# Where two sets of PSUM evictions run: the query bias adds ahead of a transpose, and the copy of the transposed queries on another engine

## The chip, the cores and the metric

The kernel runs on all 8 cores of one Trainium2 chip. Each core works on 2 of the 16 sequences, and the cores do not talk to each other. The metric is the device time of the slowest core in microseconds.

Engine names in the profile: PE is TensorE (PEld its weight loads), DVE is VectorE, ACT is ScalarE, POOL is GpSimd, SP is SyncE. Each of them works through its own list of instructions in order.

## The reference

One layer of attention with a separable softmax kernel, and one feed-forward block with ternary weights, each followed by an addition and a layer norm:

```
q, k, v = x @ Wq.T + bq, x @ Wk.T + bk, x @ Wv.T + bv      # 16 heads of 64
q_k = exp(q - max(q));  k_k = exp(k - max(k))              # max over the 64 of a head
kv    = einsum('bhsd,bhse->bhde', k_k, v);  k_sum = sum over s of k_k
denom = einsum('bhqd,bhd->bhq', q_k, k_sum) + 1e-6
y     = einsum('bhqd,bhde->bhqe', q_k, kv) / denom
x = layernorm(x + y @ Wo.T + bo)
x = layernorm(x + relu(x @ ternary(W1).T + b1) @ ternary(W2).T + b2)
```

x is 16 x 2048 x 1024 in fp32, W1 is 4096 x 1024.

## The kernel before

The program is written out by hand: a small class keeps one list of instructions for each engine, and each instruction carries the semaphore values that it waits for. The order in which the Python code emits instructions is the order in each engine's list. Every product is taken in bf16 with the operand split into a high and a low half (three matmuls for a product of two split operands, two where the weight is ternary).

The first phase (up to about 833 us) makes k, v, `kvacc` and the sums of k for both sequences, and quantizes W1 and W2. The second phase is the one that the change touches. It runs over 16 groups of two tiles of 128 tokens (8 groups a sequence), software-pipelined by one group. For each group the code emits, in this order:

- `emit_qproj`: 48 matmuls for tile 0 into PSUM banks p0 and p1, and 48 for tile 1 into p2 and p3 (L285 to L305, the last of a tile is L302).
- `emit_x1tr` for tile 1 of the previous group: TensorE transposes `x1` into p6 and p7 (L747), ScalarE writes the high half `x1Th` (L755), VectorE the low half `x1Tl` (L761).
- `emit_qb_evacs`: VectorE adds the bias and evicts both tiles' queries to `qb`, two instructions a tile (L680, L685).
- `emit_ffn` of the previous group: 32 blocks, each of 16 matmuls of 256 columns (L1003, L1013, the last L1008) into p0 or p1, two ScalarE evictions (L1017, L1020), a VectorE subtraction (L1024), and 8 matmuls into p4 to p7 (L954). The steps of the query softmax are injected between the blocks. At its end VectorE evicts p4 to p7 in four steps into `ot2` (L1036, L1041).
- `load_x_tile`, twice: the next group's x tiles are loaded, ScalarE writes their high half `xgh` (L262) and VectorE their low half `xgl` (L266).
- `emit_attn_rest`: for each of the two tiles, TensorE transposes the scaled queries `qs` into p4 and p5 (L829), ScalarE copies them to `qsT` (L839; it shares its memory with `qb`, and the profile calls it `qb`), TensorE multiplies by `kvacc` into p6 and p7 (L857, 16 instructions a tile in the profile), ScalarE writes the high half `yTh` (L868) and VectorE the low half `yTl` (L873). Then come 96 matmuls of the output projection (L894 to L915), their eviction, and the first layer norm.
- `emit_x1tr` for tile 0.

The timeline merges neighbouring instructions of one line that touch: a row with "x16" for L857 is the product of one tile.

The first block of the feed-forward writes p0 and so waits for `qb_evac[0]`, and for `x1T_rr[0]`, the first of the two low halves; its fifth weight block waits for the second:

```
                    w = (e_w1,
                         (sV, max(st2["h_evac"][cb], st2["x1T_rr"][par][0],
                                  st2["qb_evac"][0] if c < 2 else 0)),
                         (sS, st2["h_hi"][cb]))
                elif fc == 4:
                    w = ((sV, st2["x1T_rr"][par][1]),)
```

In the attention stage the transposes of a tile wait for the scaled queries and for the last readers of p4 or p5 on VectorE (`f4v`, `f5v`) and on ScalarE (`f4s`, `f5s`). The product with `kvacc` waits for the last VectorE reader of p6 or p7 (`f6v`, `f7v`), which is the second tile's `ot2` step, and for the copy of the transposed queries.

Group 0 has no feed-forward before it: there the query softmax of both tiles runs in one piece, and `emit_seq_boundary(1)` (three VectorE copies of `kvacc` out of PSUM, L435 to L439, a transpose L451 and a copy L455) is emitted between `emit_qproj` and `emit_qb_evacs`.

Of the kernel before, what the change touches and what calls it, by code (L numbers as in the profile page):

```python
# [9 lines left out]
AF = mybir.ActivationFunctionType  # L10
AX = mybir.AxisListType
OP = AluOpType
# [11 lines left out]
TG = 2  # L24
# [36 lines left out]
def build_program(p2_groups=NG):  # L61
# [84 lines left out]
    sT = mksem("sT")  # L146
    sV = mksem("sV")
    sS = mksem("sS")
    sG = mksem("sG")
# [29 lines left out]
    def ev(eng, sem, fn, waits=()):  # L179
        es = ENG_SEM.get(eng)  # L180
        if es is not None:
            assert sem is es, f"{eng} ops must inc their engine sem"
            sw = (es, es.n)
            sch.op(eng, fn, waits=waits, inc=sem, inc_n=1, self_wait=sw)
        else:
            sch.op(eng, fn, waits=waits, inc=sem, inc_n=1)
        sem.n += 1
        return sem.n
# [11 lines left out]
    for bsrc, bdst in ((bkd, bk_r), (bvd, bv_r)):  # L200
# [4 lines left out]
                waits=(eB,))  # L205
# [193 lines left out]
    e_kvz = [0, 0]  # L399
# [63 lines left out]
    for si in range(NSEQ):  # L463
        for i in range(NT):
# [23 lines left out]
            if pend_kv is not None:  # L488
# [5 lines left out]
                op0=OP.mult, op1=OP.add),  # L494
                waits=((sT, max(e_kp, e_kvmm_kb[kb])),))
            ev_kevac = ev("vector", sV, lambda e, kb=kb: e.scalar_tensor_tensor(
                kkern[kb][:, 512:1024], p1[:, 0:512], 1.0, bk_r[:, 512:1024],
                op0=OP.mult, op1=OP.add))
# [15 lines left out]
                waits=((sT, max(e_vpmm, e_kvmm_kb[kb])), (sG, e_gconst)))  # L514
# [22 lines left out]
    for g in reversed(p1_guards):  # L537
# [29 lines left out]
    st2 = {  # L567
        "r1_evac": [ev_kevac, ev_vevac],
        "qb_evac": [0, 0],
        "qp_mm": [0, 0],  # L570
        "qb_free": [eS1, eS1],
        "ffnout_evac": 0,
        "h_evac": [0, 0],
        "h_hi": [0, 0],
        "w1_free": [eT1, eT1, eT1],
# [32 lines left out]
        waits=(eB, (sT, eT1), (sV, eV1), (sS, eS1), (sG, eG1),  # L608
               e_scr_all[0], e_scr_all[1], e_ksum_out[1], (sGAM, 16)))
    e_bias_q = eB  # L610
# [54 lines left out]
    qpb = [(p0, p1), (p2, p3)]  # L665

    def emit_qproj(si, gi):
        for ti in range(TG):
            bp = (gi * TG + ti) % 4
            pa, pb_ = qpb[ti]  # L670
            e_qp = proj3(bp, wq_h, wq_l, pa, pb_,
                         ((sV, max(xg_state["split"][bp],
                                   st2["r1_evac"][ti])),),
                         set_tfree=True)
            st2["qp_mm"][ti] = e_qp

    def emit_qb_evacs():
        for ti in range(TG):
            pa, pb_ = qpb[ti]
            silent("vector", lambda e, ti=ti, pa=pa: e.scalar_tensor_tensor(  # L680
                qb[ti][:, 0:512], pa[:, 0:512], 1.0, bq_r[:, 0:512],
                op0=OP.mult, op1=OP.add),
                waits=((sT, st2["qp_mm"][ti]), e_bias_q))
            st2["qb_evac"][ti] = ev("vector", sV, lambda e, ti=ti, pb_=pb_:
                                    e.scalar_tensor_tensor(  # L685
                qb[ti][:, 512:1024], pb_[:, 0:512], 1.0, bq_r[:, 512:1024],
                op0=OP.mult, op1=OP.add))
# [125 lines left out]
    def emit_attn_rest(si, gi):  # L813
        par = gi % 2
        e_yv = [0, 0]
        for ti in range(TG):
            e_qsT_r = [0, 0]
            for rr in range(2):
                bankQ = p4 if rr == 0 else p5
                fv = "f4v" if rr == 0 else "f5v"  # L820
                fs = "f4s" if rr == 0 else "f5s"
                e_tr = 0
                for j in range(4):
                    c = rr * 4 + j
                    w = ()
                    if j == 0:
                        w = ((sV, max(st2["qsc"][ti], st2[fv])),
                             (sS, st2[fs]))
                    fn = (lambda e, c=c, j=j, ti=ti, bankQ=bankQ: e.transpose(  # L829
                        bankQ[:, j * 128:(j + 1) * 128],  # L830
                        qs[ti][:, c * 128:(c + 1) * 128], ident[:]))
                    if j == 3:
                        e_tr = ev("tensor", sT, fn, waits=w)
                    else:
                        silent("tensor", fn, waits=w)
                if rr == 1:
                    st2["qs_free"][ti] = e_tr
                e_qsT_r[rr] = ev("scalar", sS, lambda e, rr=rr, ti=ti,
                                 bankQ=bankQ: e.activation(  # L839
                    qsT[ti][:, rr * 4:(rr + 1) * 4, :].rearrange(  # L840
                        "p a b -> p (a b)"), bankQ[:, 0:512], AF.Identity),
                    waits=((sT, max(e_tr, st2["qsT_free"][ti])),))
                st2[fs] = e_qsT_r[rr]
            e_yev_s = 0
            e_yev_v = 0
            for rr in range(2):
                bankY = p6 if rr == 0 else p7
                fv = "f6v" if rr == 0 else "f7v"
                e_ymm = 0
                for j in range(4):  # L850
                    pr = rr * 4 + j
                    w = ()
                    if j == 0:
                        w = ((sV, st2[fv]), (sG, e_kvz[si]),
                             (sS, e_qsT_r[rr]))
                    fn = (lambda e, pr=pr, j=j, ti=ti, si=si, bankY=bankY:
                          e.matmul(  # L857
                        bankY[:, j * 128:(j + 1) * 128],
                        kvacc[si][:, pr * 129:pr * 129 + 128],
                        qsT[ti][:, pr, :], start=True, stop=True))  # L860
                    if j == 3:
                        e_ymm = ev("tensor", sT, fn, waits=w)
                    else:
                        silent("tensor", fn, waits=w)
                if rr == 1:
                    st2["qsT_free"][ti] = e_ymm
                e_yev_s = ev("scalar", sS, lambda e, rr=rr, ti=ti, bankY=bankY:
                             e.activation(  # L868
                    yTh[ti][:, rr * 4:(rr + 1) * 4, :].rearrange(
                        "p a b -> p (a b)"), bankY[:, 0:512], AF.Identity),  # L870
                    waits=((sT, max(e_ymm, st2["yT_free"][ti])), (sS, e_yev_s)))
                e_yev_v = ev("vector", sV, lambda e, rr=rr, ti=ti, bankY=bankY:
                             e.scalar_tensor_tensor(  # L873
                    yTl[ti][:, rr * 4:(rr + 1) * 4, :].rearrange(
                        "p a b -> p (a b)"),
                    bankY[:, 0:512], 1.0,
                    yTh[ti][:, rr * 4:(rr + 1) * 4, :].rearrange(
                        "p a b -> p (a b)"),
                    op0=OP.mult, op1=OP.subtract), waits=((sS, e_yev_s),))
                st2[fv] = e_yev_v  # L880
            e_yv[ti] = e_yev_v
# [223 lines left out]
    for idx, (si, gi) in enumerate(groups):  # L1105
        if gi == 0:
            st2["ksrep_dma"] = dma_in(sKS, lambda e, si=si: e.dma_start(
                out=ksrep[:],
                in_=ksum_hbm[si, :][None, :].broadcast_to([128, D])),
                waits=(e_ksum_out[si], (sV, st2["ksrep_free"])))  # L1110
        if idx == 0:
            load_xt(si, gi, 0)
            load_xt(si, gi, 1)
        emit_qproj(si, gi)
        if idx == 0:
            emit_seq_boundary(1)
            st2["f4v"] = ev_kvevac
            st2["f5v"] = ev_kvevac
            st2["f6v"] = ev_kvevac
            st2["f7v"] = e_kr_last  # L1120
        if pend is not None:
            emit_x1tr(pend[0], pend[1], tis=(1,))
            emit_qb_evacs()
            inj2 = (mk_ln2_injector(pprev[0], pprev[1], pprev_r2)
                    if pprev is not None else None)

            def inject(c, si=si, gi=gi, inj2=inj2):
                emit_qchain_tile(si, gi, c)
                if inj2 is not None:
                    inj2(c)  # L1130
            emit_ffn(pend[0], pend[1], inject=inject)
            pprev = pend
            pprev_r2 = tuple(st2["r2_ev"])
        else:
            emit_qb_evacs()
            for cc in (2, 3, 4, 10, 11, 12):
                emit_qchain_tile(si, gi, cc)
        if idx + 1 < len(groups):
            nsi, ngi = groups[idx + 1]
            load_x_tile(nsi, ngi * TG + 0)  # L1140
            load_x_tile(nsi, ngi * TG + 1)
        emit_attn_rest(si, gi)
        if idx + 1 < len(groups):
            nsi, ngi = groups[idx + 1]
            load_xt(nsi, ngi, 0)
            load_xt(nsi, ngi, 1)
        emit_x1tr(si, gi, tis=(0,))
        pend = (si, gi)
# [86 lines left out]
```

How the kernel before makes its waits and increments, by code:

```python
    def replay(self, name, e):  # L41
        seen = {}
        for fn, waits, inc, inc_n, self_wait in self.ops[name]:
            allw = waits if self_wait is None else (waits + (self_wait,))
            for sem, val in allw:
                if val <= 0 or seen.get(id(sem), -1) >= val:
                    continue
                e.wait_ge(sem.h, val)
                seen[id(sem)] = val
            ins = fn(e)
            if inc is not None:
                ins.then_inc(inc.h, inc_n)
```

## Time and profile before

| | before |
|---|---|
| median of 3 runs | 3608.76 us (3608.67 to 3609.65) |
| the profiled execution, slowest core | 3608.77 us |
| span of that core, first to last instruction | 3607.2 us |
| spans of the 8 cores | 3597.1 to 3607.2 us |
| TensorE matmul busy | 3344.3 us, 93% of the span |
| VectorE busy | 1333.8 us, 37% |
| ScalarE busy | 951.7 us, 26% |
| mean granted TensorE clock | 0.979 |

Busy shares are averages over both phases. A row of a timeline has the start, the time taken (of all merged instructions together), the engine, the line and the operation; in brackets stands how long the engine had been idle and what it waited for. In a list of waits the columns are the total, the number of times and the longest. "PEclk" is the granted clock of TensorE, where 1.00 is 2.4 GHz.

### The profile page before, as it was taken

The numbers are of one execution on the slowest core, as the hardware profiler recorded it, in microseconds if no ns is written. First come the engines' busy times: TensorE is split into PE (matmuls) and PEld (weight loads), VectorE is DVE, ScalarE is ACT, GpSimd is POOL, SyncE is SP. The second block draws the span as 40 slices with busy tenths as digits, with TensorE's granted clock in tenths as the row PEclk, the third lists the DMA queues.
The fourth block names the chain that finished last, engine by engine and source line by source line (L and its number), as shares of the span: only waits on it lengthen the run. The fifth ranks groups of instructions, "written<-read, shape, count | busy, mean of one in ns | idle before, by whom it ended". The sixth has DMA issues, their size and how long they took to land.

```text
span 3607.2 us, 53930 instructions; the slowest of 8 cores (3597.1 to 3607.2 us)
## 1 busy us (share of the span) xinstructions
PE 3344.3 (93%) x19971; PEld 1998.5 (55%) x19971; DVE 1333.8 (37%) x1871; ACT 951.7 (26%) x1665; POOL 121.0 (3%) x253
## 2 busy tenths in 40 slices
PE   3999989997999999999999999999999999999987
PEld 1445435454656565656565656555565656565655
DVE  4655366663323333232323242323232323323221
ACT  2110000001223232323232332323232323232332
POOL 0000010000000000000000000000000000000000
PEclk9999989998999999999999999999999999999999
DMA  5553155552425242525252424333343424242424
GB/s 180 154 164 121 60 175 163 164 152 76 132 79 157 75 159 78 165 70 168 70 161 75 148 95 140 108 120 115 108 132 91 147 79 157 77 159 76 158 77 132
DMA packets 247424, 443.44 MB, mean 123 GB/s; under 512 B 22640, under 2 KB 88192, under 8 KB 247168
## 3 DMA queue, kind: packets, MB, share of 16 engines
q1 hardware_dynamic: 226688, 370.24, 33.4%
q0 software_dynamic: 20480, 69.75, 5.7%
q8 instruction: 165, 2.70, 0.3%
q14 instruction: 91, 0.75, 0.1%
HBM read 406.34 MB, written 33.56 MB: 122 GB/s over the span
## 4 chain that ended last, share of the span: by engine, by line
PE 80%; DVE 8%; ACT 4%; DMA 4%; issue 2%; DVEq 0%; ACTq 0%; POOL 0%; SPq 0%; POOLq 0%
PE p L954 21%; PE p L1003 11%; PE p L1013 10%; PE p L285 4%; PE p L291 4%; PE p L288 4%; PE p L297 4%; PE p L294 4%; PE p L305 3%; DMA wsl<-w1r 2%; PE p L857 2%; PE p L897 2%; PE p L906 2%; PE p L900 2%; PE p L903 2%
## 5 line engine op out<-in xcount | busy, mean ns | idle before, releaser
L1003 PE MATMUL p<-x1Th,w1s 128*128 128x256 bf16 x4096 | 947.1, 277 | 57.4 <-DVE qb L685 56.0
L1013 PE MATMUL p<-x1Tl,w1s 128*128 128x256 bf16 x3584 | 832.8, 277 | 0.0
L1024 DVE SCALAR_TENSOR_TENSOR hl<-h,hh 128x256 bf16<-128x256 f32 x512 | 217.8, 425 | 1241.0 <-ACT h L1020 1232.6
L954 PE MATMUL p<-w2s,hh 128*128 128x512 bf16 x2048 | 609.0, 379 | 26.4 <-DVE hl L1024 26.2
L954 PE MATMUL p<-w2s,hl 128*128 128x512 bf16 x2048 | 609.0, 379 | 0.0
L1017 ACT ACTIVATE hh<-p,b_c 128x256 bf16<-128x256 f32 x512 | 243.8, 476 | 1060.9 <-PE p L1008 1055.1
L1003 PEld LDWEIGHTS p<-x1Th,w1s 128*128 128x128 bf16 x4096 | 407.4, 99 | 165.9 <-issue 61.8
L1013 PEld LDWEIGHTS p<-x1Tl,w1s 128*128 128x128 bf16 x3584 | 356.5, 99 | 97.2
L954 PEld LDWEIGHTS p<-w2s,hl 128*128 128x128 bf16 x2048 | 200.2, 98 | 241.8
L954 PEld LDWEIGHTS p<-w2s,hh 128*128 128x128 bf16 x2048 | 196.4, 98 | 175.4 <-issue 44.3
L1020 ACT ACTIVATE h<-p,b_c 128x256 f32<-128x256 f32 x512 | 243.8, 476 | 49.2 <-ACT hh L1017 2.6
L508 ACT ACTIVATE kkern<-kkern 128x1024 f32<-128x1024 f32 x32 | 33.9, 1058 | 628.9 <-DVE kkern L503 628.9
L285 PE MATMUL p<-wk_h,xgh 128*128 128x512 bf16 x256 | 98.4, 385 | 70.1 <-DVE wk_l L231 53.8
L1008 PE MATMUL p<-x1Tl,w1s 128*128 128x256 bf16 x512 | 141.3, 276 | 0.0
L786 ACT ACTIVATE qs<-x,lnt 128x1024 f32<-128x1024 f32 x32 | 36.8, 1151 | 337.7 <-DVE lnt L782 337.7
L761 DVE SCALAR_TENSOR_TENSOR x1Tl<-p,x1Th 128x512 bf16<-128x512 f32 x64 | 44.3, 692 | 214.2 <-ACT x1Th L755 210.8
L329 DVE TENSOR_REDUCE absps<-wsl 128x1 f32<-128x1024 f32 x64 | 78.1, 1220 | 95.2 <-DMA wsl<-w1r 59.7
L288 PE MATMUL p<-wk_h,xgh 128*128 128x512 bf16 x256 | 98.5, 385 | 0.0
L291 PE MATMUL p<-wk_l,xgh 128*128 128x512 bf16 x256 | 98.3, 384 | 0.0
L297 PE MATMUL p<-wk_h,xgl 128*128 128x512 bf16 x256 | 98.0, 383 | 0.0
L294 PE MATMUL p<-wk_l,xgh 128*128 128x512 bf16 x256 | 98.0, 383 | 0.0
L285 PE MATMUL p<-wv_h,xgh 128*128 128x512 bf16 x256 | 97.0, 379 | 0.0
(155 smaller groups left out, 4313.8 us busy)
## 6 DMA issues: line engine op xcount, KB each, us to landing
w1s<-w1q SPq DMA_DIRECT2D x467, 256.0 KB, 3.0
w2s<-w2q SPq DMA_DIRECT2D x467, 256.0 KB, 2.6
xg<-xfm SPq DMA_DIRECT2D x64, 512.0 KB, 6.8
wsl<-w1r SPq DMA_DIRECT2D x64, 512.0 KB, 4.5
wsl<-w2r SPq DMA_DIRECT2D x64, 512.0 KB, 4.3
xt<-xtm SPq DMA_DIRECT2D x32, 512.0 KB, 3.5
out<-ot POOLq DMA_DIRECT2D x32, 512.0 KB, 4.6
w1s<-w1q POOLq DMA_DIRECT2D x45, 256.0 KB, 3.1
```

The lines of the kernel that those rows point to most:

```text
L285: silent("tensor", lambda e, c=c, st=st, bp=bp, wh=wh, pa=pa: e.matmul(pa[:, 0:512], xgh[bp][:, c, :], wh[:, c, 0:512], start=st, stop=Fal ...
L288: silent("tensor", lambda e, c=c, st=st, bp=bp, wh=wh, pb_=pb_: e.matmul(pb_[:, 0:512], xgh[bp][:, c, :], wh[:, c, 512:1024], start=st, st ...
L291: silent("tensor", lambda e, c=c, bp=bp, wl=wl, pa=pa: e.matmul(pa[:, 0:512], xgh[bp][:, c, :], wl[:, c, 0:512], start=False, stop=False))
L294: silent("tensor", lambda e, c=c, bp=bp, wl=wl, pb_=pb_: e.matmul(pb_[:, 0:512], xgh[bp][:, c, :], wl[:, c, 512:1024], start=False, stop=F ...
L297: silent("tensor", lambda e, c=c, sp=sp, bp=bp, wh=wh, pa=pa: e.matmul(pa[:, 0:512], xgl[bp][:, c, :], wh[:, c, 0:512], start=False, stop=sp))
L954: stf=stf, spf=spf: e.matmul(PB[4 + 2 * ti + nci][:, 0:512], hbuf[:, ti * 128:(ti + 1) * 128], w2s[wb][:, nci * 512:(nci + 1) * 512], star ...
L1003: e.matmul(hp[:, 0:TG * 128], w1s[wb][:, fc, :], x1Th[par][:, fc, :], start=(fc == 0), stop=False), waits=w)
L1008: par=par, hp=hp: e.matmul(hp[:, 0:TG * 128], w1s[wb][:, fc, :], x1Tl[par][:, fc, :], start=False, stop=True))
L1013: hp=hp: e.matmul(hp[:, 0:TG * 128], w1s[wb][:, fc, :], x1Tl[par][:, fc, :], start=False, stop=False))
L1017: e_hi = ev("scalar", sS, lambda e, c=c, cb=cb, hp=hp: e.activation(hh[cb][:], hp[:, 0:TG * 128], AF.Relu, bias=b1_c[:, c:c + 1]), waits=( ...
L1020: e_h32 = ev("scalar", sS, lambda e, c=c, cb=cb, hp=hp: e.activation(h32[cb][:], hp[:, 0:TG * 128], AF.Relu, bias=b1_c[:, c:c + 1]))
L1024: e.scalar_tensor_tensor(hl[cb][:], h32[cb][:], 1.0, hh[cb][:], op0=OP.mult, op1=OP.subtract), waits=((sS, e_h32),))
```

## The change

Two edits, both in the second phase.

1. The query evictions (L680, L685) are emitted inside `emit_qproj`, each tile's right after its 48 matmuls. `emit_qb_evacs` and the table `qp_mm` go away. In VectorE's list they now stand ahead of the `x1Tl` instructions of tile 1 (and in group 0 ahead of `emit_seq_boundary(1)`).
2. The copy of the transposed queries from PSUM to `qsT` (L839) is issued on VectorE as `tensor_copy`, not on ScalarE as an Identity activation. The semaphores of the readers follow.

```diff
@@ emit_qproj
                          set_tfree=True)
-            st2["qp_mm"][ti] = e_qp
-
-    def emit_qb_evacs():
-        for ti in range(TG):
-            pa, pb_ = qpb[ti]
             silent("vector", lambda e, ti=ti, pa=pa: e.scalar_tensor_tensor(
                 qb[ti][:, 0:512], pa[:, 0:512], 1.0, bq_r[:, 0:512],
-                op0=OP.mult, op1=OP.add),
-                waits=((sT, st2["qp_mm"][ti]), e_bias_q))
+                op0=OP.mult, op1=OP.add), waits=((sT, e_qp), e_bias_q))
@@ emit_attn_rest
-                e_qsT_r[rr] = ev("scalar", sS, lambda e, rr=rr, ti=ti,
-                                 bankQ=bankQ: e.activation(
+                e_qsT_r[rr] = ev("vector", sV, lambda e, rr=rr, ti=ti,
+                                 bankQ=bankQ: e.tensor_copy(
                     qsT[ti][:, rr * 4:(rr + 1) * 4, :].rearrange(
-                        "p a b -> p (a b)"), bankQ[:, 0:512], AF.Identity),
+                        "p a b -> p (a b)"), bankQ[:, 0:512]),
                     waits=((sT, max(e_tr, st2["qsT_free"][ti])),))
-                st2[fs] = e_qsT_r[rr]
+                st2[fv] = e_qsT_r[rr]
@@ emit_attn_rest, product with kvacc
-                        w = ((sV, st2[fv]), (sG, e_kvz[si]),
-                             (sS, e_qsT_r[rr]))
+                        w = ((sV, max(st2[fv], e_qsT_r[rr])),
+                             (sG, e_kvz[si]))
@@ the loop over groups, both branches
-            emit_qb_evacs()
```

## Rows read from the trace of the kernel before

**Rows 1.** The page's busy times: engine, us (share of the span), instructions.
```profile
PE 3344.3 (93%) x19971; PEld 1998.5 (55%) x19971; DVE 1333.8 (37%) x1871; ACT 951.7 (26%) x1665; POOL 121.0 (3%) x253
```

**Rows 2.** Waits of TensorE from 860 to 3600 us.
```profile
PE p L1003 <- DVE qb L685: 56.0, 15, 4.1
PE p L829 <- DVE ot L1041: 28.1, 15, 1.9
```

**Rows 3.** Timeline around the feed-forward start after 2106 us, all engines.
```profile
2106.06 0.38 PE L297 MATMUL p<-wq_h,xgl 128*128 128x512 bf16 x1
...
2106.28 0.38 PE L302 MATMUL p<-wq_h,xgl 128*128 128x512 bf16 x1
...
2107.24 1.29 ACT L755 ACTIVATE x1Th<-p 128x512 bf16<-128x512 f32 x2 [11.52 <-PE p L747]
2108.01 1.49 DVE L761 SCALAR_TENSOR_TENSOR x1Tl<-p,x1Th 128x512 bf16<-128x512 f32 x2 [11.32 <-ACT x1Th L755]
...
2110.40 0.69 DVE L685 SCALAR_TENSOR_TENSOR qb<-p,bq_r 128x512 f32<-128x512 f32 x1
...
2111.24 0.27 PE L1003 MATMUL p<-x1Th,w1s 128*128 128x256 bf16 x1 [3.71 <-DVE qb L685]
...
2111.35 0.27 PE L1013 MATMUL p<-x1Tl,w1s 128*128 128x256 bf16 x1
```

**Rows 4.** Timeline around the attention start after 2053 us, all engines.
```profile
2053.11 0.59 PE L954 MATMUL p<-w2s,hl 128*128 128x512 bf16 x2
...
2053.95 0.69 DVE L1036 SCALAR_TENSOR_TENSOR ot<-p,x 128x512 f32<-128x512 f32 x1 [2.38 <-PE p L954]
...
2055.59 1.06 PE L829 MATMUL p<-ident,qs 128*128 128x128 f32 x8 [1.88 <-DVE ot L1041]
...
2056.34 0.69 DVE L1041 SCALAR_TENSOR_TENSOR ot<-p,x 128x512 f32<-128x512 f32 x1
2056.36 1.29 ACT L839 ACTIVATE qb<-p 128x512 f32<-128x512 f32 x2 [2.94 <-PE p L829]
2057.14 2.55 DVE L266 SCALAR_TENSOR_TENSOR xgl<-xg,xgh 128x1024 bf16<-128x1024 f32 x2
...
2057.28 3.45 PE L857 MATMUL p<-qb,kv 128*128 128x128 f32 x16 [0.63 <-DVE ot L1041]
2059.18 0.60 ACT L868 ACTIVATE yTh<-p 128x512 bf16<-128x512 f32 x1 [1.53 <-PE p L857]
2059.95 0.69 DVE L873 SCALAR_TENSOR_TENSOR yTl<-p,yTh 128x512 bf16<-128x512 f32 x1 [0.26 <-ACT yTh L868]
...
2060.89 0.60 ACT L868 ACTIVATE yTh<-p 128x512 bf16<-128x512 f32 x1 [1.11 <-PE p L857]
...
2062.32 2.02 PE L857 MATMUL p<-qb,kv 128*128 128x128 f32 x16 [0.51 <-ACT qb L839]
...
2064.18 0.38 PE L894 MATMUL p<-wo_h,yTh 128*128 128x512 bf16 x1
```

**Rows 5.** Timeline of TensorE at another group's attention start.
```profile
1886.05 2.02 PE L857 MATMUL p<-qb,kv 128*128 128x128 f32 x16 [0.63 <-DVE ot L1041]
...
1891.52 0.38 PE L894 MATMUL p<-wo_h,yTh 128*128 128x512 bf16 x1
```

**Rows 6.** Stretches: length, matmul time (count), granted clock, DMA share, GB/s.
```profile
1197.80:1200.80 3.00, 3.00 (x16) 0.50 0.14 51
...
2112.20:2115.60 3.40, 3.40 (x18) 0.50 0.07 11
```

**Rows 7.** Timeline of VectorE: copies of fp32 out of PSUM.
```profile
813.12 0.56 DVE L435 COPY kv<-p 128x387 f32<-128x387 f32 x1
...
814.45 0.43 DVE L439 COPY kv<-p 128x258 f32<-128x258 f32 x1
```

**Rows 8.** Timeline of group 0's attention start, all engines.
```profile
852.68 3.66 PE L857 MATMUL p<-qb,kv 128*128 128x128 f32 x16 [4.91 <-ACT qb L839]
...
854.35 2.55 DVE L266 SCALAR_TENSOR_TENSOR xgl<-xg,xgh 128x1024 bf16<-128x1024 f32 x2
```

More of the change, by code:

```diff
@@ L569, in build_program @@
         "qb_evac": [0, 0],
-        "qp_mm": [0, 0],
         "qb_free": [eS1, eS1],
@@ L1134, in build_program @@
         else:
-            emit_qb_evacs()
             for cc in (2, 3, 4, 10, 11, 12):
```

## The prediction

> **What bounds the kernel now.** I read the page's shares first. TensorE is busy 93% of the span, so time is won or lost only where TensorE stands still or runs at its lower clock [rows 1]. Then I read TensorE's own waits in the second phase. Two of them lie where the change works, and both come once in each of the 16 groups of that phase: at the start of the feed-forward it waits for the last query eviction on VectorE, 56.0 us in 15 waits (3.7 each), and at the start of the attention for the `ot2` evictions on VectorE, 28.1 us in 15 [rows 2]. Then I read the two places in order of time.
>
> Feed-forward start: the last query matmul starts at 2106.28 and takes 0.38. TensorE goes on with the x1 transposes until 2107.53 and is then idle for 3.71. The chain is ScalarE's first high half (2107.24), VectorE's two low halves (2108.01 to 2109.50), and behind them, in VectorE's order, `qb[0]`, which ends at 2111.09 with the matmul at 2111.24 [rows 3].
>
> Attention start: VectorE evicts `ot2` in four steps from 2053.95 to 2057.03 and then makes the low halves of the next two x tiles, 2.55 us. ScalarE is free meanwhile, and copies the transposed queries at 2056.36, as soon as they are there. So the first product with `kvacc` (Y0) starts at 2057.28, the second tile's (Y1) at 2062.32 and the output projection at 2064.18 [rows 4]. Those are 6.90 us from Y0 to the projection. In a group where the clock did not fall they are 5.47 [rows 5].
>
> The clock: a stretch that is full of matmuls runs at 0.50 of 2.4 GHz right after the 3.71 us pause [rows 6]. I asked for that stretch in all 15 feed-forward starts, and it read 0.50 in each. At the attention start it is 0.50 in 5 of the 15 groups that have an `ot2` eviction; the first of the five stands in [rows 6]. What TensorE did before: 1.88 us idle, 1.06 of transposes, 0.63 idle [rows 4]. A stretch of 3.4 us at half the clock, full of work, loses 1.7.
>
> **Part 1: the query evictions go ahead of the x1 transposes.** Nothing is added, four VectorE instructions of 0.69 us are moved. Those of tile 0 now run while TensorE projects tile 1, behind low halves that are long done, so they cost nothing. That cover is 48 matmuls at 0.22 apiece [rows 3], 10 us; without it they would cost the 1.6 us that they cost now. Those of tile 1 wait for the last query matmul, which ends at 2106.66. The lag from a matmul's end to VectorE is 0.25 (2053.70 to 2053.95 in [rows 4]), so they start at 2106.91 and, at 0.80 apiece with the gap between instructions, let the next one start at 2108.50. What stands behind that new wait on VectorE are the two low halves of x1, and TensorE waits for those: they start at 2108.50 in place of 2108.01. The first ends at 2109.19. The first feed-forward matmul needs no more than that, since `qb[0]` is long out, and starts 0.15 later, at 2109.34 instead of 2111.24. The second low half ends at 2109.99 and is needed only from the fifth weight block on, after eight matmuls at 0.11 (2111.24 to 2111.35), at about 2110.2, so it is just in time. Won: 1.90 us at each of 15 starts, 28.5.
>
> The pause that is left is 1.81 us, from 2107.53 to 2109.34. It is shorter than the 1.88 and 0.63 that brought the lower clock in only 5 of 15 groups, and far from the 3.71 that brought it in all. I take it that the clock holds: 15 × 1.7 = 25.5 us. Ends for this term: 0 if it falls as before, 25.5 if never; 17 if it falls as often as at the attention start. Part 1 gives −54.0 us.
>
> **Part 2: the copy of the transposed queries goes from ScalarE to VectorE.** Four evictions a group. What one costs on VectorE: copies of 387 and 258 fp32 elements out of PSUM took 0.56 and 0.43 [rows 7], 1.0 ns an element on top of 0.17, so 0.69 for 512, against 0.60 on ScalarE (half of the 1.29 for two). The duration is not the point; the queue is. The loop issues the next tiles' low halves before the attention stage, so on VectorE the new copy stands behind all four `ot2` steps and both of these. They end at 2059.69. The copy of the first half runs from 2059.79 to 2060.48, and with a lag of 0.2 (0.15 and 0.25 in [rows 3, 4]) Y0 starts at 2060.68 instead of 2057.28: **+3.40**. ScalarE, which had covered this by running beside VectorE, is idle there.
>
> Then the second tile. Its copy stands behind the first tile's last `yTl`, which starts 0.77 after ScalarE's `yTh` (2059.18 to 2059.95), so at 2061.66 counted from the second `yTh`. It ends at 2062.35; the copy takes until 2063.14, and Y1 starts at 2063.34 instead of 2062.32: **+1.02**. The order before had this copy on ScalarE beside the `yTl`. Together 4.42 us a group, the same at either clock, as the steps between Y0 and the `yTl` are not touched. The output projection that follows is unbroken TensorE work, so nothing takes it back. 14 groups (1 to 14) × 4.42 = 61.9 us.
>
> The clock again: TensorE now does 1.06 us of transposes between pauses of 1.88 and about 4.0. The second alone is longer than the 3.71 that always brought the fall. So I expect the lower clock in all of these groups. It was there in 4 of the 14 already; the other 10 pay 6.90 − 5.47 = 1.43 each, 14.3 us. Ends: 0, and 14.3 plus a second slow stretch in each of 15 groups (there is one more pause, ahead of Y1), 15 × 1.7 = 25.5 on top.
>
> The last group has no next tiles: its copy starts at 2057.14 on this clock face and ends at 2057.83, Y0 is 0.75 late, Y1 1.02 more, 1.8 in all. Group 0 has no feed-forward before it: Y0 at 852.68 waits for ScalarE, and VectorE's low halves end only at 856.90 [rows 8], so Y0 comes at about 857.9, 5.2 late, and about 0.8 more at Y1 (the `yTl` ahead are themselves late there). Also, the `kvacc` copies of the second sequence (0.56, 0.56, 0.43) now stand behind the evictions of tile 1, while two evictions leave that place; that is about 1.0 us late. Group 0: +7.0.
>
> On ScalarE four activations a group go away. It was waiting there, so this gives nothing. No DMA is added or moved, and the issue order on the DMA queues stays.
>
> **The sum.** −54.0 + 61.9 + 14.3 + 1.8 + 7.0 = +31.0 us. The profiled execution took 3608.77, which is the median of the runs (3608.76) as well: 3608.8 + 31.0 = **3640 us**, 0.9% slower.
>
> **The rivals.** *The clock still falls at the feed-forward start.* For it: at the attention start barely more idle time brought it in 5 of 15. Against: 1.81 is the only pause there. Price 25.5: 3665 if always, 3648 if in 5 of 15.
>
> *A second slow stretch at the attention start.* For it: two pauses follow each other with little work between. Against: Y0 and eight transposes lie between them. Price up to 25.5: 3665.
>
> *The copy runs at twice the rate.* Then 512 elements take 0.17 + 0.26 = 0.43, 0.26 less in both places of 15 groups, 8 us: 3632. The two copies of [rows 7] speak against it, as each further element costs a full nanosecond. The Trainium skill, page "VectorE: DVE Perf Modes", section "The perf-mode tier table (the rule you actually need)", allows `tensor_copy` up to twice the rate from any PSUM source, and a later section of the page takes that back for fp32. By the first statement the sum would be 3632, by the second it stays.
>
> *Faster: the next tiles' low halves do not hold up the copy.* If VectorE had done both of them by the time the `ot2` steps end, for instance in the 2.38 us in which it waits for TensorE [rows 4], 2.65 us a group (with their gaps) would drop out, 14 × 2.65 = 37, and with a pause hardly longer than today's the 14.3 for the clock go too: 31 − 37 − 14 = −20, 3589. It decides as soon as the attention delay falls under (54.0 − 8.8)/14 = 3.2 us a group. Against it: the order of issue on one engine, low halves last, which the rows show.
>
> *No difference that can be told.* Gain and loss cancel, with some of the low halves out of the way.
>
> **How the numbers follow.** A difference of about 0.2% (7 us) can be told from no change. Chances: forecast 0.63 (its own range 3628 to 3652), clock falls at the feed-forward start 0.12, second slow stretch 0.10, copy at double rate 0.04, faster 0.06, no difference 0.05. The range 3622 to 3667 holds all cases of a slower kernel and leaves out the last two and the tails. So faster 0.06, same 0.05, slower 0.89.
>
> **What would show it.** In the changed profile the copy is a VectorE COPY of 128x512 at 0.69 that starts 0.1 after the x tiles' low half; TensorE's wait for `qb` at the feed-forward start is gone, and a wait of 1.8 for the x1 low half has its place (27 us in 15); TensorE's waits for the new copy are about 4.0 us and 1 to 2 us a group; the clock is 1.00 after the feed-forward start and 0.50 after the attention start in every group. From the start of the last feed-forward matmul block to the output projection a group is 4.4 to 5.9 longer. The prediction is wrong if the copy runs ahead of the low halves, or if the lower clock stays at the feed-forward start.

## The result

The changed kernel takes 3643.75 us in the median of ten executions, against 3609.7 for the kernel before in the same comparison. Some executions of any kernel here run with a die's cores at a visibly lower clock; the ratio, and all times and ratios below, are of the others, which took 3640.1 to 3644.3 us here. The ratio is 1.0091, with a 95% interval from 1.0079 to 1.0103: 0.9% slower. The forecast was 3640, or 1.0086. The profiled execution took 3640.11 us, 31.3 more than the one of before; the forecast sum was 31.0.

### The profile after

The page's busy times. TensorE does the same work, VectorE has 64 instructions more and ScalarE 64 fewer than in [rows 1]:

```profile
PE 3346.8 (92%) x19971; PEld 2010.5 (55%) x19971; DVE 1378.0 (38%) x1935; ACT 913.4 (25%) x1601; POOL 121.1 (3%) x253
```

TensorE's waits from 860 to 3640 us, to be read against [rows 2]. Line numbers have moved: L996 is the old L1003, L822 the old L829, L850 the old L857, L832 the copy of the transposed queries.

```profile
PE p L850 <- DVE qb L832: 76.8, 31, 4.1
PE p L822 <- DVE ot L1034: 28.5, 15, 2.2
PE p L996 <- DVE x1Tl L754: 26.9, 16, 1.7
```

The 56.0 us ahead of the feed-forward are gone, and a wait of half that size has their place, for x1's low half. The wait for `ot2` is as it was. New, and larger than what was won, are 76.8 us in which the product with `kvacc` waits for the copy.

The timeline around a feed-forward start, which answers to [rows 3]:

```profile
2125.78 0.38 PE L302 MATMUL p<-wq_h,xgl 128*128 128x512 bf16 x1
...
2126.34 0.69 DVE L674 SCALAR_TENSOR_TENSOR qb<-p,bq_r 128x512 f32<-128x512 f32 x1 [8.83 <-PE p L302]
2126.75 1.29 ACT L748 ACTIVATE x1Th<-p 128x512 bf16<-128x512 f32 x2 [11.80 <-PE p L740]
2127.14 0.69 DVE L678 SCALAR_TENSOR_TENSOR qb<-p,bq_r 128x512 f32<-128x512 f32 x1
2127.93 1.49 DVE L754 SCALAR_TENSOR_TENSOR x1Tl<-p,x1Th 128x512 bf16<-128x512 f32 x2
2128.77 0.27 PE L996 MATMUL p<-x1Th,w1s 128*128 128x256 bf16 x1 [1.73 <-DVE x1Tl L754]
```

Tile 1's two evictions run ahead of x1's low halves, the first low half ends at 2128.62, and the feed-forward starts 0.15 later. The pause is 1.73 us where it was 3.71.

The timeline around an attention start, which answers to [rows 4]:

```profile
2070.48 1.06 PE L822 MATMUL p<-ident,qs 128*128 128x128 f32 x8 [1.88 <-DVE ot L1034]
...
2072.03 2.55 DVE L266 SCALAR_TENSOR_TENSOR xgl<-xg,xgh 128x1024 bf16<-128x1024 f32 x2
2074.68 1.49 DVE L832 COPY qb<-p 128x512 f32<-128x512 f32 x2
2075.52 3.75 PE L850 MATMUL p<-qb,kv 128*128 128x128 f32 x16 [3.98 <-DVE qb L832]
2077.72 0.60 ACT L861 ACTIVATE yTh<-p 128x512 bf16<-128x512 f32 x1 [8.48 <-PE p L850]
...
2080.20 0.69 DVE L866 SCALAR_TENSOR_TENSOR yTl<-p,yTh 128x512 bf16<-128x512 f32 x1 [1.01 <-ACT yTh L861]
2080.99 1.49 DVE L832 COPY qb<-p 128x512 f32<-128x512 f32 x2
2081.83 2.02 PE L850 MATMUL p<-qb,kv 128*128 128x128 f32 x16 [1.32 <-DVE qb L832]
...
2083.69 0.38 PE L887 MATMUL p<-wo_h,yTh 128*128 128x512 bf16 x1
```

The transposed queries are in PSUM after 2071.5, and VectorE takes them up at 2074.68, right behind the two x low halves. ScalarE's row says that it had been idle for 8.48 us. The second copy stands right behind the first tile's last `yTl`.

Three stretches (length, matmul time, granted clock, DMA share, GB/s), to be read against [rows 6]. The first stands right after that feed-forward start, the second behind the start of that group's first product, the third at the start of the first product of the last group:

```profile
2129.30:2134.30 5.00, 4.70 (x37) 1.00 0.21 52
```

```profile
2075.60:2078.60 3.00, 3.00 (x14) 0.50 0.00 0
```

```profile
3462.70:3465.70 3.00, 2.96 (x14) 0.50 0.67 225
```

After the feed-forward start the clock is 1.00 in 15 of 15 groups, where before it was 0.50 in 15 of 15. At the attention start it is 0.50 (once 0.51) in 15 of 15, where before it was 0.50 in 5. The last group, which has no x tiles, has its fall too; the slow stretch is there half as long as in the others, 3.4 us against 6.8.

### The profile page after: what moved, and what is told of

It reads as the page before. It is cut to its first block, busy times and chain, and to the rows that moved or that the text cites. A ratio compares the mean times of both kernels' runs of the same rounds, so it can differ in the third digit from the quotient of the medians.

```text
span 3638.6 us, 53913 instructions; the slowest of 8 cores (3627.1 to 3638.6 us)
## 1 busy us (share of the span) xinstructions
PE 3346.8 (92%) x19971; PEld 2010.5 (55%) x19971; DVE 1378.0 (38%) x1935; ACT 913.4 (25%) x1601; POOL 121.1 (3%) x253
## 4 chain that ended last, share of the span: by engine, by line
PE 80%; DVE 9%; DMA 4%; ACT 3%; issue 2%; DVEq 0%; ACTq 0%; POOL 0%; SPq 0%; POOLq 0%
PE p L947 22%; PE p L996 11%; PE p L1006 10%; PE p L285 4%; PE p L288 4%; PE p L291 4%; PE p L294 4%; PE p L297 4%; PE p L305 3%; PE p L850 3%; DMA wsl<-w1r 2%; PE p L896 2%; PE p L890 2%; PE p L899 2%; PE p L893 2%
## 5 line engine op out<-in xcount | busy, mean ns | idle before, releaser
L996 PE MATMUL p<-x1Th,w1s 128*128 128x256 bf16 x4096 | 923.3, 273 | 27.4 <-DVE x1Tl L754 26.9
L1006 PE MATMUL p<-x1Tl,w1s 128*128 128x256 bf16 x3584 | 812.2, 273 | 0.0
L996 PEld LDWEIGHTS p<-x1Th,w1s 128*128 128x128 bf16 x4096 | 401.2, 98 | 129.6 <-issue 32.0
L850 PE MATMUL p<-qb,kv 128*128 128x128 f32 x512 | 91.8, 353 | 87.0 <-DVE qb L832 87.0
L1001 PE MATMUL p<-x1Tl,w1s 128*128 128x256 bf16 x512 | 139.7, 273 | 0.0
L850 PEld LDWEIGHTS p<-qb,kv 128*128 128x128 f32 x512 | 85.2, 260 | 94.3 <-issue 94.3
```

The lines of the kernel that those rows point to most:

```text
L850: e.matmul(bankY[:, j * 128:(j + 1) * 128], kvacc[si][:, pr * 129:pr * 129 + 128], qsT[ti][:, pr, :], start=True, stop=True))
L996: e.matmul(hp[:, 0:TG * 128], w1s[wb][:, fc, :], x1Th[par][:, fc, :], start=(fc == 0), stop=False), waits=w)
L1006: hp=hp: e.matmul(hp[:, 0:TG * 128], w1s[wb][:, fc, :], x1Tl[par][:, fc, :], start=False, stop=False))
```

## The experiments

The first edit is called part 1 below, the second part 2. A "slow stretch" is one in which TensorE's granted clock is 0.50.

### Part 1 alone (e1_part1)

```diff
@@ emit_attn_rest, against the changed kernel
-                e_qsT_r[rr] = ev("vector", sV, lambda e, rr=rr, ti=ti,
-                                 bankQ=bankQ: e.tensor_copy(
+                e_qsT_r[rr] = ev("scalar", sS, lambda e, rr=rr, ti=ti,
+                                 bankQ=bankQ: e.activation(
...
-                st2[fv] = e_qsT_r[rr]
+                st2[fs] = e_qsT_r[rr]
```

> The first edit alone: query evictions inside the query projection, copy of the transposed queries still on ScalarE. Theory (stall and clock): 15 feed-forward starts each win 1.90 us of waiting and 1.7 us of half-clock work, 54.0 us in all: 3555, with the clock at 1.00 after every feed-forward start and a TensorE wait of about 1.8 us there. Rival 1 (the clock still falls there): 28.5 us won, 3580. Rival 2 (the tile 1 evictions ahead of the x1 low halves cost as much as the early ones of tile 0 give): within 7 us of 3609.

Ratio to the kernel before 0.9845 (0.9816 to 0.9873), 3552.6 to 3556.7 us. TensorE's waits, and the stretch after a feed-forward start:

```profile
PE p L822 <- DVE ot L1034: 28.5, 15, 2.2
PE p L996 <- DVE x1Tl L754: 26.9, 16, 1.7
```

```profile
1076.90:1081.90 5.00, 4.70 (x37) 1.00 0.15 52
```

The clock is 1.00 in all 15 such stretches, and on the other seven cores as well. The theory gave 3555 and holds; 3580, the price with the clock's fall kept, is far outside.

### Part 2 alone (e2_part2)

The reverse: the evictions stay in `emit_qb_evacs`, the copy goes to VectorE.

```diff
@@ emit_attn_rest, against the kernel before
-                e_qsT_r[rr] = ev("scalar", sS, lambda e, rr=rr, ti=ti,
-                                 bankQ=bankQ: e.activation(
+                e_qsT_r[rr] = ev("vector", sV, lambda e, rr=rr, ti=ti,
+                                 bankQ=bankQ: e.tensor_copy(
...
-                st2[fs] = e_qsT_r[rr]
+                st2[fv] = e_qsT_r[rr]
```

> The second edit alone: only the copy of the transposed queries goes to VectorE. Theory (queue): 85 us lost (61.9 in groups 1 to 14, 14.3 for the clock, 1.8 in the last group, 7.0 in group 0, less the 1.0 that was for the moved evictions): 3693, and the first edit and the second add up to what both do. Rival 1 (the engine is only slower): 64 copies x 0.09 us, 6 us, 3615. Rival 2 (the two edits only lose together, since the evictions shift VectorE's work): under 3640.

Ratio 1.0230 (1.0200 to 1.0259), 3692.7 and 3693.3 us. Both waits stand here side by side:

```profile
PE p L857 <- DVE qb L839: 76.7, 31, 4.4
PE p L1003 <- DVE qb L685: 55.6, 15, 3.7
```

The two parts add up within their intervals: −1.55% and +2.30% (each ± 0.29) make +0.75%, and together they measure +0.91% (0.79 to 1.03). In us from the profiled executions, 3556.71 − 3608.77 = −52.1 and 3693.26 − 3608.77 = +84.5, in sum +32.4 against +31.3.

### The x low halves out of the copy's way (e3_late_x)

```diff
@@ the loop over groups, against the changed kernel
-            load_x_tile(nsi, ngi * TG + 0)
-            load_x_tile(nsi, ngi * TG + 1)
...
@@ inside emit_attn_rest, behind the low halves of y, ahead of the output projection
+        if nxt is not None:
+            load_x_tile(nxt[0], nxt[1] * TG + 0)
+            load_x_tile(nxt[0], nxt[1] * TG + 1)
```

> The changed kernel, with the loading and splitting of the next two x tiles emitted inside the attention stage, behind both tiles' low halves of y and ahead of the output projection, so that VectorE has no x low halves between its ot2 steps and the copy. Theory (the copy is late because it stands behind those low halves): the first product is late by 0.75 us and not 3.4, the second by 1.02 more; 15 x 1.77 plus some 4 in group 0 against the first edit alone, and more falls of the clock than the 5 of 15 of before, up to 15, 7 to 14 us: 3590 to 3600. Rival (VectorE is the wrong engine for this copy, wherever it stands): stays at 3640. If the x tiles come too late for the next query projection, a TensorE wait shows at the first query matmul.

Ratio 0.9954 (0.9935 to 0.9974), 3592.6 to 3594.2 us: 47 to 50 us less than the changed kernel, with the copy still on VectorE. The timeline of an attention start:

```profile
2049.64 1.06 PE L822 MATMUL p<-ident,qs 128*128 128x128 f32 x8 [1.88 <-DVE ot L1037]
...
2050.39 0.69 DVE L1037 SCALAR_TENSOR_TENSOR ot<-p,x 128x512 f32<-128x512 f32 x1
2051.18 1.49 DVE L832 COPY qb<-p 128x512 f32<-128x512 f32 x2
2052.02 2.02 PE L850 MATMUL p<-qb,kv 128*128 128x128 f32 x16 [1.32 <-DVE qb L832]
...
2056.04 1.49 DVE L832 COPY qb<-p 128x512 f32<-128x512 f32 x2
2056.87 2.02 PE L850 MATMUL p<-qb,kv 128*128 128x128 f32 x16 [1.95 <-DVE qb L832]
...
2060.97 2.55 DVE L266 SCALAR_TENSOR_TENSOR xgl<-xg,xgh 128x1024 bf16<-128x1024 f32 x2 [0.46 <-ACT xgh L262]
```

The first product starts 2.38 us after the transposes, against 5.04 in the changed kernel and 1.69 in the one before. So the larger part of the loss is the place in VectorE's queue and not the engine's speed. `load_x_tile` moved as a whole, the loading and ScalarE's high halves with it. That it was VectorE's low halves that held up the copy is read from the rows: in the changed kernel the copy starts 0.1 us after them (2074.58 and 2074.68), and here 0.1 us after the last `ot2` step. No wait at the first query matmul shows, so the x tiles are still early enough. What is left over part 1 alone is 36 us in the profiled executions. In the groups at full clock the time from the transposes to the output projection is 8.82 us against 7.16, with the copy behind the last `ot2` step and the second copy behind `yTl`: 25 us in 15 groups. The other 11 are the clock: in this trace 12 of 15 attention starts have a slow stretch, against 5 with part 1 alone.

### The copy on VectorE for one tile only (e6_tile1_on_dve, e9_tile0_on_dve)

Both on top of part 1, with the choice `if ti == 1` or `if ti == 0` around the copy.

> The first edit, and the copy of the transposed queries on VectorE for tile 1 only; tile 0 stays on ScalarE. Theory: only the second term of the working is left, 1.02 us in 15 groups and about 0.8 in group 0, 16 us over the first edit alone (3555), and up to 14 us for the clock: 3571 to 3585. Rival (the delay of the second copy comes from the late first one and vanishes with it): 3555 to 3560.

Ratio 0.9944 (0.9924 to 0.9963), 3588.4 to 3590.5 us, 33 over part 1 alone and so just past the upper end of 30. Of one group:

```profile
2046.21 1.06 PE L822 MATMUL p<-ident,qs 128*128 128x128 f32 x8 [1.88 <-DVE ot L1042]
...
2047.77 2.56 DVE L266 SCALAR_TENSOR_TENSOR xgl<-xg,xgh 128x1024 bf16<-128x1024 f32 x2
...
2050.42 1.49 DVE L874 SCALAR_TENSOR_TENSOR yTl<-p,yTh 128x512 bf16<-128x512 f32 x2
2052.01 1.49 DVE L833 COPY qb<-p 128x512 f32<-128x512 f32 x2
2052.85 3.64 PE L858 MATMUL p<-qb,kv 128*128 128x128 f32 x16 [2.04 <-DVE qb L833]
```

The second product starts 6.64 us after the transposes, 1.34 and not 1.02 later than the 5.30 of a group with the copy on ScalarE at full clock. The reason shows in the rows: once the first product is not late, the two `yTl` themselves queue behind the x low halves, and the second copy behind them. The 1.02 was right only for a first product that is already late. The rest is the clock, as each of groups 1 to 14 of this trace has a slow stretch.

> The first edit, and the copy of the transposed queries on VectorE for tile 0 only. Theory: the first term of the working is left, 3.4 us in 14 groups, 0.75 in the last, 5.2 in group 0, 54 us over the first edit alone (3556), and 14 to 20 us for the clock, which falls in all 15: 3624 to 3630. The two single-tile kernels then lose more together than both copies do (84 us), since each pays for the clock's falls (14 us) by itself. Rival (the delay is set by the second tile): under 3590.

Ratio 1.0053 (1.0031 to 1.0074), 3623.8 and 3630.3 us: the theory's 3624 to 3630. The two single-tile kernels lose 33 and 68 to 75 us over part 1 alone, over 100 in sum, where both copies together lose 84 to 87; the clock's falls are paid in each of them, with a slow stretch in 14 of 15 groups in either trace.

### How much of part 1 is the clock (e4_q1_last, e7_one_more_op)

Here `emit_qb_evac` is the old `emit_qb_evacs` for one tile.

```diff
@@ e4, against the kernel before: in emit_qproj
+            if ti == 0:
+                emit_qb_evac(0)
@@ e4: in the loop over groups (and so in group 0)
             emit_x1tr(pend[0], pend[1], tis=(1,))
-            emit_qb_evacs()
+            emit_qb_evac(1)
```

> The first edit for tile 0 only: its evictions stay inside the query projection, those of tile 1 go behind the x1 low halves again; copy on ScalarE. Theory: the first x1 low half starts at once, so the wait at the feed-forward start is 1.3 us and not 1.8, 15 x 0.49 = 7 us less than with the first edit alone: 3548. Rival (the tile 1 evictions are hidden behind ScalarE's high half in either order): same as the first edit alone, 3555.

Ratio 0.9812 (0.9793 to 0.9832), 3540.4 to 3544.8 us, about 13 under part 1 alone where 7 were expected. The wait shrank as worked out, from 26.9 to 20.7 us:

```profile
PE p L1005 <- DVE x1Tl L763: 20.7, 16, 1.3
```

The rest lies at the attention start, which this edit does not touch. On the profiled core no slow stretch is left there in 15 groups, against 5 of 15 with part 1 alone. This is not one core's chance: of the eight cores, five have none with e4 and the others 1 or 2, where with part 1 alone each has 4 or 5. One stretch at the same place in either kernel, part 1 alone first:

```profile
2034.80:2037.80 3.00, 3.00 (x16) 0.50 0.45 167
```

```profile
2028.30:2031.30 3.00, 2.29 (x22) 1.00 0.47 175
```

The pause ahead of it is 1.88 us in both. Five falls at 1.43 are 7 us, which closes the account.

```diff
@@ e7: part 1, and one query eviction of tile 1 done twice
+            if ti == 1:
+                for _ in range(1):
+                    st2["qb_evac"][ti] = ev("vector", sV, lambda e, ti=ti, pb_=pb_:
+                                            e.scalar_tensor_tensor(
+                        qb[ti][:, 512:1024], pb_[:, 0:512], 1.0,
+                        bq_r[:, 512:1024], op0=OP.mult, op1=OP.add),
+                        waits=((sV, st2["qb_evac"][ti]),))
```

> The first edit, and one eviction of tile 1's queries done a second time (0.69 us on VectorE, same values) ahead of the x1 low halves, so that the wait at the feed-forward start is 2.6 us and not 1.8. Theory (pause and clock): 15 x 0.8 = 12 us of waiting, and since 1.8 lies under and 3.7 over what brings the lower clock, some of the 15 starts fall to 0.50 again, each 1.7 us: 3567 to 3592, with as many slow stretches as the time over 3567 divided by 1.7. Rival (the clock's part is not real, only waiting counts): 3567 with no more slow stretches than the first edit alone has.

Ratio 0.9931 (0.9909 to 0.9953); seven of eight runs lie between 3576.9 and 3581.7 us, some 25 over part 1 alone; the eighth took 3609.0. The wait, and the stretches after two neighbouring feed-forward starts:

```profile
PE p L1003 <- DVE x1Tl L761: 39.2, 16, 2.9
```

```profile
1251.40:1256.40 5.00, 5.00 (x31) 0.66 0.15 52
1421.50:1426.50 5.00, 4.71 (x38) 1.00 0.19 52
```

A mean of 0.66 over 5.0 us is 3.4 us at 0.50. With a pause of 2.5 us, 8 of 15 starts are slow: 12.3 us of waiting (39.2 − 26.9) and 8 × 1.7 = 13.6 us of slow work are 25.9. From the output projection to the next transposes, the 15 groups of the profiled core take 25.5 us longer than with part 1 alone. On the other cores 6 to 10 starts are slow. At 1.7 us of pause it was 0 of 15, at 3.7 us 15 of 15 on the profiled core. The clock's part of the gain is real.

### A faster version (e5_banks, e8_banks_late_x)

```diff
@@ e5: on top of e4, at the end of emit_ffn (e_r2a: the first ot2 step of a tile)
-        st2["f4v"] = max(st2["f4v"], e_r2_t[0])
+        st2["f4v"] = max(st2["f4v"], e_r2a[0])
-        st2["f6v"] = max(st2["f6v"], e_r2_t[1])
+        st2["f6v"] = max(st2["f6v"], e_r2a[1])
```

> The first edit for tile 0 only, and besides each of the four PSUM banks of the feed-forward output is released by its own ot2 step, not two banks by the second step of a tile. Theory: the query transposes start 0.8 us earlier and the product with kvacc 0.8 us earlier, 15 x 0.83 = 12 us, and with the shorter pauses ahead of them the 5 falls of the clock at the attention start go (5 x 1.4 = 7): 3529. Rival 1 (the copy on ScalarE or the last ot2 step still sets the start): same as with the first edit for tile 0 only, 3548. Rival 2 (the clock falls there as before): 3536.

Ratio 0.9807 (0.9783 to 0.9830), 3535.9, 3543.4 and 3560.3 us: not to be told from e4. The expected 3529 was missed. The 3560.3 is the profiled execution, in which cores 6 and 7 had a granted clock of 0.81 from 59 to 222 us, in the first phase, which the edit does not touch. So the rows are of core 4, at one attention start:

```profile
2025.27 2.02 PE L859 MATMUL p<-qb,kv 128*128 128x128 f32 x16 [0.27 <-DVE ot L1039]
2025.91 2.55 DVE L266 SCALAR_TENSOR_TENSOR xgl<-xg,xgh 128x1024 bf16<-128x1024 f32 x2
...
2028.13 1.28 ACT L841 ACTIVATE qb<-p 128x512 f32<-128x512 f32 x2
2028.57 1.49 DVE L875 SCALAR_TENSOR_TENSOR yTl<-p,yTh 128x512 bf16<-128x512 f32 x2
2029.52 2.02 PE L859 MATMUL p<-qb,kv 128*128 128x128 f32 x16 [1.36 <-ACT qb L841]
```

The first product did start 0.8 us earlier against the `ot2` steps, but the second comes 4.25 us after it and not 3.60. (In the last group, which has no x tiles, it is 3.60 still.) It writes p6 (`f6v` in the code), which the first tile's `yTl` still has to read, and that stands behind the x low halves until 2028.57 and ends at 2029.26. The releaser that the last row names, ScalarE's copy, had its first half done at 2028.73, before that. It is the same queue again that cost part 2 its 3.4 us. On core 0, against e4, the 15 groups win 11.8 us from the output projection to the next transposes and lose 9.6 from there to the output projection.

The last kernel therefore joins e5's and e3's edits.

> The kernel with one PSUM bank released by each ot2 step, and the x low halves moved behind the low halves of y as well. Theory (there the second product waited for the first tile's low half of y, which stood behind the x low halves on VectorE): the second product comes 3.6 us after the first again and not 4.25, 15 x 0.65 = 10 us, and the output projection starts 0.8 us earlier against the end of the feed-forward than with tile 0's evictions moved alone: 3541 - 12 = 3529. Rival 1 (ScalarE's x high halves, which move too, cost as much elsewhere; or the second product is held by ScalarE): no better than 3536 to 3541. Rival 2: the clock falls more often at the attention start, up to 1.4 us each.

Ratio 0.9789 (0.9771 to 0.9807), 3529.3 to 3535.8 us, with three of the four at 3530: the theory's 3529, and 2.1% faster than the kernel before. Its interval overlaps that of e4; by their times it is some 11 us faster, by the ratios 8. TensorE's wait for the `ot2` steps ahead of the transposes is down from 28.1 in e4 to 16.2 and 2.5, and the second product comes 3.61 us after the first again:

```profile
PE p L831 <- DVE ot L1042: 16.2, 15, 1.1
PE p L831 <- DVE ot L1047: 2.5, 15, 0.2
```

```profile
2018.49 2.02 PE L859 MATMUL p<-qb,kv 128*128 128x128 f32 x16 [0.27 <-DVE ot L1042]
...
2022.10 2.02 PE L859 MATMUL p<-qb,kv 128*128 128x128 f32 x16 [0.71 <-ACT qb L841]
```

## Why the prediction was right

*The feed-forward start.* Worked out: −54.0 us, half waiting, half clock. From the first matmul of the output projection to the transposes of the next group, which is where this lies, the 15 groups of the profiled core sum to 2464.6 us before and 2409.8 after: −54.8. Part 1 alone gives −52 to −56. The waiting part was 1.98 a start and not 1.90, since VectorE took up tile 1's eviction 0.56 after the start of the last query matmul and not 0.63. The clock part was all of its upper end: no fall in 15 starts, on any of the eight cores. e7 shows that this was not far from an edge, as 0.8 us more brings it back in half the groups.

*The attention start.* Worked out for groups 1 to 15: 61.9 + 14.3 + 1.8 = 78.0. From the transposes to the output projection these sum to 115.2 us before and 195.2 after: +80.0. The first product is late by 3.35 (5.04 − 1.69 after the start of the transposes; worked out 3.40). From there to the output projection it takes 8.16 us in 12 of the 14 full groups (8.44 and 7.86 in the other two), where 5.47 + 1.02 + 1.43 = 7.92 were worked out. The term that was under-sized is the clock's: the slow stretch is 6.8 us long in all 14 groups and now covers the first product from its start (2.20 us to ScalarE's first `yTh`, against 1.90 in [rows 4]). That is 14 × 0.24 = 3.4 us. So the second rival, a second slow stretch, came true in part: not as one more fall ahead of the second product, but as a stretch twice as long, and for a seventh of its price, since much of the added slow time fell on the pause. The first product's 0.05 (0.7 us in 14 groups), and delays of a few tenths that some groups had before and lack now (0.6), give part of it back. In a group that had no fall before, the whole is 6.05 us (13.21 against 7.16), just over the 5.9 named as the upper end.

*The counts.* The two waits do not come in each of 16 groups, as the first paragraph has it, but in 15, as [rows 2] and all the sums have it.

*The last group and group 0.* Worked out +1.8 and +7.0. The last group takes 8.55 us from the transposes to the output projection before and 10.22 after, +1.7. In group 0 the copy starts at 856.44, and the transposes-to-projection time rises from 13.97 to 20.28, +6.3. That its transposes start 0.6 earlier and not 1.0 later is the first phase's doing, whose last query matmul came 1.3 us sooner in this execution (831.55 and 832.87); without it the term would be about +7.0.

*How close the sum came.* The deviations are −0.8 at the feed-forward starts, +2.0 at the attention starts and −1.3 in group 0, and 0.4 us come behind the last output projection; they leave +0.3. That they cancel so well is luck. That each term is within 2 us of its place is not.

*The cause of the 3.4 us.* It was said to be the queue and not the engine. e3 shows it: with the splitting of the next x tiles moved, 47 to 50 us come back although the copy stays on VectorE. The copy takes 0.69 us a half (1.49 for two with the gap), as worked out from [rows 7], so the rival of a double-rate copy is out.

*The 1.02 us.* Right where the first product is late; by itself (e6) it is 1.34.

What stays open: why the 1.88 us pause at the attention start brings a slow stretch in 5 of 15 groups with part 1 alone, in none with e4 on five of the eight cores (one or two on the others), and in 3 to 5 on five cores of e8 (one or two on the others), where the pause ahead of the transposes is only 1.1 us.

## What to carry to other kernels

When an eviction moves to another engine, look up what stands ahead of it in that engine's list at that moment, not how long it takes there: the 0.09 us that a copy takes longer make at most 6 us in 64 copies here, of 84 that part 2 cost. In this kernel, work for a later stage (here the next tiles' low halves) belongs behind everything that TensorE will wait for in this one. And a pause of TensorE has two prices, the waiting and the slow work behind it; one that is shortened by half can win back both.

## What the runs showed of the hardware that was not expected

The granted clock after a pause is not a yes or no of the pause's length alone. On the profiled cores it never fell after a single pause of 1.7 us (0 of 15), fell after 2.5 us in 8 of 15, and after 3.7 us in 15 of 15. Even 3.7 us is not certain: with part 2 alone, three of the eight cores have one start in 15 that stays fast, here on core 0 right behind a pause of 3.71 us:

```profile
1618.10:1623.10 5.00, 4.70 (x38) 1.00 0.18 52
```

At the attention start pauses of 1.88 and 0.6 us gave 5 of 15 in two kernels and 0 of 15 on the profiled core of e4, which differs from part 1 alone only in where tile 1's two evictions stand in VectorE's list, for a wait that comes some 50 us later in the group. With 1.88 and 1.3 us (e3) it was 12 of 15. So a local edit can move the clock's falls at a place that it does not touch, here by 7 us of 3550, and a saving below that size needs the clock's rows beside it before it is believed.
